# Order of the row picks, one-hots, transpositions and dense weights in a fused CIN and top-layer kernel

**Profiler page.** The page is one execution under the profiler, slowest core; times in us unless marked ns, Lnnn a source line. Parts: engine busy times, 40 slices in busy tenths (PEclk is TensorE's granted clock), DMA queues, the critical chain, the costliest instruction groups (busy, mean ns, idle before and its releaser), DMA issues.

```text
span 480.0 us, 25232 instructions
## 1 busy us (share of the span) xinstructions
PE 434.5 (91%) x11009; PEld 395.6 (82%) x11009; DVE 366.0 (76%) x1460; ACT 292.1 (61%) x791; POOL 301.1 (63%) x311
## 2 busy tenths in 40 slices
PE   3687636798999999999999999999999999999997
PEld 2355526587999999999989898899999999999996
DVE  8979899968887979696949595969788697965000
ACT  2357356453676767585848476666657676859633
POOL 5877787777777777777777777777777770000000
PEclk9798796989999999999999999999999999999999
DMA  8900100412112121212121111211111210000000
GB/s 268 292 14 14 17 10 14 128 39 39 20 20 39 22 39 21 41 18 43 17 44 16 25 35 22 38 22 38 23 37 22 41 19 11 7 9 7 8 8 2
DMA packets 31021, 18.58 MB, mean 39 GB/s; under 512 B 21648, under 2 KB 29760, under 8 KB 30784
## 3 DMA queue, kind: packets, MB, share of 16 engines
q1 hardware_dynamic: 19808, 10.54, 8.0%
q0 software_dynamic: 9728, 5.00, 7.1%
q10 hardware_dynamic: 1376, 1.44, 1.0%
HBM read 15.53 MB, written 0.04 MB: 32 GB/s over the span
## 4 chain that ended last, share of the span: by engine, by line
PE 78%; DVE 12%; issue 1%; ACT 0%; DVEq 0%
PE ps_t L835 28%; PE ps_z L862 22%; PE ps_s L848 10%; PE ps L897 6%; DVE one_hot L396 4%; PE ps L887 3%; PE ps L888 3%; DVE prod L557 2%; DVE prod L563 2%; PE ps L904 2%; PE ps_z L872 1%; DVE late L476 1%; PE ps L885 1%; DVE et L528 1%; PE ps_z L870 1%
## 5 line engine op out<-in xcount | busy, mean ns | idle before, releaser
L382 POOL DMA_INDIRECT gathered<-in_tbl,idx_all x304 | 300.3, 988 | 95.0 <-issue 92.3
L661 ACT ACTIVATE tt<-ps_t 32x96 f32<-32x96 f32 (+5 forms) x528 | 200.6, 380 | 128.9 <-PE ps_t L835 101.1
L835 PE MATMUL ps_t<-bd,prod 64*45 64x54 f32 (+1 forms) x8192 | 160.9, 224 | 16.7 <-issue 11.5
L835 PEld LDWEIGHTS ps_t<-bd,prod 64*64 64x64 f32 (+1 forms) x8192 | 142.8, 134 | 35.2 <-issue 20.9
L862 PE MATMUL ps_z<-tt,cw 128*128 128x128 f32 x928 | 122.1, 281 | 0.7 <-ACT late L725 0.7
L862 PEld LDWEIGHTS ps_z<-tt,cw 128*128 128x128 f32 x928 | 109.8, 192 | 3.9 <-issue 1.3
L557 DVE TENSOR_TENSOR prod<-et,ps_e 128x16 f32<-128x16 f32 (+3 forms) x832 | 94.6, 193 | 0.0
L396 DVE TENSOR_SCALAR one_hot<-ids_b,row_no 125x896 bf16<-125x896 f16 x160 | 94.4, 666 | 0.1
L563 DVE TENSOR_TENSOR prod<-et,ps_e 128x256 f32<-128x256 f32 (+2 forms) x192 | 81.9, 482 | 1.1
L516 DVE TENSOR_REDUCE gathered<-ps_s 128x128 f32<-128x384 f32 (+1 forms) x32 | 16.1, 502 | 62.0 <-PE ps_s L848 62.0
L848 PE MATMUL ps_s<-hot_table,one_hot 125*128 125x96 bf16 x1056 | 53.8, 211 | 9.6 <-DVE one_hot L396 7.3
(11 more groups left out here) (110 smaller groups left out, 220.8 us busy)
## 6 DMA issues: line engine op xcount, KB each, us to landing
gathered<-in_tbl,idx_all POOLq DMA_INDIRECT x304
ids_b<-hot_ids SPq DMA_DIRECT2D x14, 224.0 KB
late<-tt SPq DMA_DIRECT2D x144, 6.5 KB
w2t<-in_w2t SPq DMA_DIRECT2D x2, 832.0 KB, 12.9
tt<-in_hot SPq DMA_DIRECT2D x1, 1120.0 KB, 13.1
late<-in_wt ACTq DMA_DIRECT2D x2, 512.0 KB
gathered<-in_wa SPq DMA_DIRECT2D x1, 840.0 KB, 7.2
tt<-in_wb SPq DMA_DIRECT2D x1, 840.0 KB, 9.1
```

The lines of the kernel that those rows point to most:

```text
L382: pool.indirect_dma_start(out=gathered[:, b, f * DIM:(f + 1) * DIM], out_offset=None, in_=tables[f], in_offset=bass.IndirectOffsetOnAxis(a ...
L661: return nc.scalar.activation(dst, src, ACT.Copy)
L835: last = nc.tensor.matmul(ps_t[n][first:end, u * SIDE:(u + 1) * SIDE, j * COLS:(j + 1) * COLS], prod[h][rows, r - h * HR, BASE[n] + first: ...
```

**Starting point.**

| | before |
|---|---|
| time of three runs | 476.24, 477.3, 480.79 us |
| the profiled execution's own time | 482.34 us |
| its span | 480.0 us |
| mean granted TensorE clock | 0.968 of full speed |
| TensorE matmuls busy | 434.5 us (91%) |
| VectorE busy | 366.0 us (76%) |
| ScalarE busy | 292.1 us (61%) |
| GpSimd busy | 301.1 us (63%) |

**Task.**

```python
e = jnp.stack([tbl_0[ids[:, 0]], ..., tbl_25[ids[:, 25]]], axis=1)      # (2048, 26, 32)
def _cin_layer(x_prev, x0, W, b):
    return jnp.einsum('bik,bjk,hij->bhk', x_prev, x0, W) + b[None, :, None]
x1 = _cin_layer(e, e, W1, b1)                                            # W1 (128, 26, 26)
x2 = _cin_layer(x1, e, W2, b2)                                           # W2 (128, 128, 26)
z = jnp.sum(jnp.concatenate([x1, x2], axis=1), axis=-1)                  # (2048, 256)
h = jnp.concatenate([z, dense_ctx], axis=1)                              # (2048, 272)
h = jnp.maximum(h @ W_top1 + b_top1, 0.0)
h = jnp.maximum(h @ W_top2 + b_top2, 0.0)
y = h @ W_top3
```

**Modification.** The picks for tile 0 follow base matmuls 18 and 25 instead of 12 and 16. The first one-hots are written in two halves with the packed add between them. The dense weights, six VectorE instructions of which top1 is the first user, move from tile 0 to tile 2, and the wait that keeps GpSimd's gathers off their memory moves from tile 2's gathers to tile 4's. In the loop, the first round of picks for tile s + 2 stands after 15 of the 29 pieces of z2 of tile s - 1 and ahead of the third group of triples, the second one after the first triples of tile s + 1. VectorE writes the one-hots of tile s + 2 between the two transpositions of tile s + 1 and places a first round between two products. `IDS_ROW` equals `P`, so nothing follows from it.

```diff
+
+IDS_ROW = P
...
-PICKS_AT = [12, 16]
+PICKS_AT = [18, 25]
...
@@ -376,6 +378,7 @@
                 if t == 2:
 
                     pool.wait_ge(s_base_ps, FIELDS)
+                if t == 4:
                     pool.wait_ge(s_wparts, 5)
                 wait(pool, et_done, 2 * (t - RING + 1))
...
         def _(dve):
-            def one_hots(t):
+            def one_hots(t, chunks=range(HOT_CHUNKS)):
 
                 dve.wait_ge(ids_ready[t % 2], 16 * (t // 2 + 1))
...
-                for c in range(HOT_CHUNKS):
-                    last = nc.vector.tensor_scalar(one_hot[0:HOT_P, c, :, :], ids_b[t % 2][0:HOT_P, :, 0:P],
-                                                   row_no[:, c:c + 1], None, ALU.is_equal)
-                last.then_inc(one_hot_ready, 1)
+                for c in chunks:
+                    last = nc.vector.tensor_scalar(
+                        one_hot[0:HOT_P, c, :, :],
+                        ids_b[t % 2][0:HOT_P, :, 0:IDS_ROW], row_no[:, c:c + 1], None, ALU.is_equal)
+                if chunks[-1] == HOT_CHUNKS - 1:
+                    last.then_inc(one_hot_ready, 1)
...
             dve.wait_ge(s_ids_0, 16)
-            nc.vector.tensor_copy(ids_b[0][:, :, 0:P], ids_0.rearrange("p (j s) -> p j s", s=P)).then_inc(ids_ready[0], 16)
+            nc.vector.tensor_copy(ids_b[0][:, :, 0:IDS_ROW], ids_0.rearrange("p (j s) -> p j s", s=IDS_ROW)).then_inc(ids_ready[0], 16)
             dve.wait_ge(s_row_no, 1)
-            one_hots(0)
+            one_hots(0, range(0, HOT_CHUNKS // 2))
...
             dve.wait_ge(s_pack, 32)
             nc.vector.tensor_tensor(wpack_all, wpack_all, wpack_t, ALU.add).then_inc(s_packed, 1)
+            one_hots(0, range(HOT_CHUNKS // 2, HOT_CHUNKS))
...
@@ -598,7 +604,6 @@
             dve.wait_ge(s_dn_ev, len(DENSE_TURNS))
             products(0, 0, 0)
             place_rows(0, 0)
-            dense_weights()
             dve.wait_ge(s_wz, 32)
             nc.vector.tensor_tensor(wz1[:, :, :], wz1[:, :, :], wz1_t, ALU.add).then_inc(s_wz_added, 1)
...
@@ -631,25 +636,31 @@
                 products(1, 1, n)
             one_hots(2)
             transposed(2, 0)
+            dense_weights()
+            place_rows(2, 0)
             products(2, 0, 0)
-            for n in range(2):
-                place_rows(2, n)
+            place_rows(2, 1)
             transposed(2, 1)
             products(2, 0, 1)
             one_hots(3)
 
             for s in range(2, TILES):
-                for n in range(2):
-                    products(s, 1, n)
+                products(s, 1, 0)
+                if s == 2:
+                    place_rows(3, 0)
+                products(s, 1, 1)
                 if s + 1 < TILES:
-                    for n in range(2):
-                        place_rows(s + 1, n)
-                        transposed(s + 1, n)
+                    place_rows(s + 1, 1)
+                    transposed(s + 1, 0)
                 if s + 2 < TILES:
                     one_hots(s + 2)
                 if s + 1 < TILES:
-                    for n in range(2):
-                        products(s + 1, 0, n)
+                    transposed(s + 1, 1)
+                    products(s + 1, 0, 0)
+                if s + 2 < TILES:
+                    place_rows(s + 2, 0)
+                if s + 1 < TILES:
+                    products(s + 1, 0, 1)
...
             triples(1, GPH, 0)
+            triples(1, GPH, 1)
             pick_rows(2, 0)
-            triples(1, GPH, 1)
             triples(1, GPH + 1, 0)
             pick_rows(2, 1)
             pe.wait_ge(s_cw_ev, len(CW_TURNS))
             z2_part(0, 0, 10)
             triples(1, GPH + 1, 1)
             z2_part(0, 10, N_PIECES)
+            pick_rows(3, 0)
             z1_part(0)
 
+
             for s in range(2, TILES):
-                hot = s + 1 < TILES
                 triples(s, 0, 0)
-                if hot:
-                    pick_rows(s + 1, 0)
+                if s + 1 < TILES:
+                    pick_rows(s + 1, 1)
                 triples(s, 0, 1)
                 top1(s - 2)
                 z2_part(s - 1, 0, 4)
                 triples(s, 1, 0)
-                if hot:
-                    pick_rows(s + 1, 1)
                 z2_part(s - 1, 4, 10)
                 triples(s, 1, 1)
                 z2_part(s - 1, 10, 15)
+                if s + 2 < TILES:
+                    pick_rows(s + 2, 0)
                 triples(s, 2, 0)
                 top2(s - 2)
```

More of the change, by code:

```diff
@@ L179, in build @@
         ids_h = sb("ids_h", [TILES, HOTS * P], f16)
-        ids_b = [sb(f"ids_b{p}", [P, HOTS, P + 2], f16) for p in range(2)]
+        ids_b = [sb(f"ids_b{p}", [P, HOTS, IDS_ROW + 2], f16) for p in range(2)]
         cb_own = sb("cb_own", [P, 2, OWN_BLOCKS, BLOCK])
@@ L307, in spread_ids @@
             wait(queue, one_hot_ready, hot_count(t - 2))
-            queue.dma_start(ids_b[t % 2][:, :, 0:P], ids_d[t:t + 1, :].rearrange("a (j s) -> a j s", s=P)
+            queue.dma_start(ids_b[t % 2][:, :, 0:IDS_ROW], ids_d[t:t + 1, :].rearrange("a (j s) -> a j s", s=IDS_ROW)
                             .partition_broadcast(P).rearrange("p a j s -> p (a j) s")
```

**Forecast.** VectorE was taken to bound 29 to 111 us, TensorE the rest from about 113 us. Gains of 2.3 and 2.0 us less 1.8 us gave 2.5 us, so 474.8 us, range 471.5 to 478.5.

**Effect.** The edit cost 1.3% of the run time.

The changed kernel took 484.79 us (median of 4 runs, 483.76 to 485.18) and the kernel before 478.6 us (median of 4 runs, 476.24 to 480.79): a ratio of 1.0127 with a 95% interval of 1.0069 to 1.0185. It is slower by about 6 us. The two profiled executions lie closer together, 485.14 us (span 482.9) against 482.34 us (span 480.0), since the one of before was slower than its four timed runs. The traces therefore show 3 us of the 6.

The account below looks back on a forecast made before the run.

Parts of the forecast that it names:

- The step that failed first: From about 113 us to the end TensorE works almost without a gap, nothing removed; steady tiles 24.8 us each.
- The gain of the start: Before about 113 us, where VectorE bounds: 2.3 us earlier transposition plus 2.0 us from earlier placing, less 1.8 us.
- The step up to tile 0's second transposition: Base matmuls begin about 2.9 us earlier; the next transposition starts near 35.6 us instead of 37.94, gaining 2.3.
- the stretch from there to the one-hots of tile 3: Dense weights fill VectorE's wait in tile 2; placing at 98.7 us instead of 100.48, about 1.8 to 2 us more.
- The 1.8 us for z1 and the triples: z1 of tile 0 and a first pair of sums now stand behind tile 3's pick; 1.8 us of gain goes back.
- The packed add and the dense weights: On VectorE, the add moves ahead of five of ten comparisons; dense weights, 3.38 us, leave the path into tile 0.
- The half microsecond for the one-hots: One-hots end 0.5 us early; otherwise TensorE waits 0.5 us in each of 13 tiles, about 481 us; over 1% slower 0.08.
- VectorE's saved wait: In steady tiles VectorE loses its wait of about 4 us for picks, freeing an engine that does not bound.

Follow-up runs that it names:

- the new start alone: Tile 0's picks later, packed add between one-hot halves, dense weights in tile 2, with the loop of the kernel before: 479.93 us against 481.74 us, ratio 0.996.
- the loop alone: The kernel before, its start kept, with the changed loop order on TensorE and VectorE: 486.29 us against 481.74 us, ratio 1.0084.

**Why the prediction was wrong.**

**The main cause: TensorE pauses longer inside the triple groups in the new loop.** The prediction was 474.8 us, 2.5 us less than the 477.3 us measured for the kernel before, with a chance of 0.08 for slower by over 1%; the changed kernel took 484.79 us, a ratio of 1.0127 to the kernel before. Put into the old kernel alone, the new loop made it slower by 0.84% (486.29 against 481.74 us), and the new start alone made it faster by 0.4% (479.93 us). A tile's triples run on TensorE as eight groups of 64 small matmuls. In tiles 3 to 13 these groups take 11.25 us more than undisturbed in the kernel before, 15.46 us in the changed one and 16.79 us with the loop alone; from the fourth group of tile 2 to z1 of the last tile the changed kernel needs 352.31 us instead of 349.29. With GpSimd's gathers for tiles 5 to 15 left out of both kernels, the pauses fall to 0.13 and 0.22 us, and the two loops then take the same time within 0.4 us.

**The step that failed first: "From about 113 us to the end TensorE works almost without a gap, and nothing there is removed."** The prediction took a TensorE that is shown busy as one at its rate, and counted the loop as unchanged because it holds the same instructions: a term of zero where the traces show 3.0 us. It was not at its rate: without those gathers the old kernel takes 467.44 instead of 481.74 us and a tile 24.1 us, where the prediction had 24.8 and the mean of tiles 3 to 13 was 25.4 us. The pauses are spread over groups of 64 matmuls, which take up to 2.5 us instead of 1.08, and busy time hardly shows them. The order decides how much of that rate is lost. The change took the picks of four fields (1.8 us) out from between the first two groups and put those of three there (1.2 us), and left 1.5 instead of 2.6 us between the third and fourth group. With five pieces of z2 moved into that last place, and nothing changed on VectorE, the pauses fell to 8.76 us and the time to 479.65 us, 0.9985 of before.

**The gain of the start was there, but the new order gave it all back, not 1.8 us of it.** The start was said to gain 4.3 us, of which 1.8 would go back because z1 of tile 0 and a first group of triples stand behind the first picks of tile 3. VectorE came 2.9 us earlier, not 4.3. The step up to tile 0's second transposition gained 1.5 us and not 2.3 (put at 35.6 us, it was at 36.45, held up by a gather), and the stretch from there to the one-hots of tile 3 gained 1.4 us and not 2.0. With the changed start and the old order, the fourth group of triples of tile 2 starts at 119.08 us against 122.55 us before, a gain of 3.5 us; in the changed kernel it starts at 122.42 us, a gain of 0.1 us in place of the 2.5 forecast. Of the 3.3 us between 119.08 and 122.42 us, 0.6 were there before the two programs differ. The 1.8 us for z1 and the triples came as predicted. A further 1.5 us had no term: TensorE idled 1.92 us for the one-hots (0.32 us in the old order on the changed start), the granted clock then fell to 0.50 (1.2 GHz), and the picks, z1 and triples behind the wait took that much longer. A pause shorter by 0.7 us in the next group took some of it back.

**The packed add and the dense weights were read rightly.** The add started at 11.83 instead of 14.73 us, as predicted. The dense weights, now from 89.96 us on, fit into time that VectorE had spent waiting for the second picks of tile 2 (5.25 us before, 0.43 us now).

**The half microsecond for the one-hots, the way named for a slower result, was not what happened.** That way led to 481 us by waits of 0.5 us for one-hots in each tile. From 124 to 400 us TensorE of the changed kernel waits for no other engine; in tile 4 the one-hots end at 173.56 us and the picks start at 176.08 us. The forecast that VectorE's saved wait would buy nothing held: 62.0 us of waiting for picks became 63.5 us of waiting for triples.

**What stays open.** What the pauses are isn't shown. They need the gathers, they fell when z2 work was put between the groups, and no semaphore is waited for. The run without gathers left out GpSimd's work and the transfers together, so it doesn't say which of the two matters. A triple group is the part of a tile with the most instructions per time (64 matmuls and 64 weight loads in 1.08 us, against 24 instructions in 1.5 us of z2), and the program is itself fetched by DMA during the run (86 packets, 1.41 MB in the profile), so a supply of instructions that gathers delay would fit; no run isolates it. One reading speaks against its simplest form: in the kernel before, a fetch packet between 124 and 400 us takes 1.07 us on average with the gathers and 1.12 us without. Nor is it settled what decides which group pauses: with the first round of picks made of three fields and the second of four, the time stayed (479.13 us) while the fourth group's pauses went from 3.2 to 5.8 us. The sum of pauses in one trace so moves by some 3 us between kernels of equal time; the two kernels with the new loop as changed, at 15.46 and 16.79 us, lie above the two with the old one, at 9.89 and 11.25 us, by more than that. The changed start and loop alone multiply to a ratio of 1.0044, less than 1.0127, though the intervals touch, and the profiled executions show 3 us of the 6; how large the loss is, is less sure than that there is one. Of the 2.1 us by which the changed kernel is still slower without gathers, the traces place 1.0 us in the start.

**What to carry to other kernels.**

A busy engine may still run below its rate: compare the time of one repeated group over the run, or of the same stretch of the program in two kernels, before calling a stretch full. Where many small matmuls come in dense groups beside gathers, as here, the longer operations between the groups may be worth something: moving them elsewhere cost more than the wait that the move took away. A wait that an engine off the critical path loses is no gain. A consumer moved ahead of independent work exposes the wait which that work had covered, and here TensorE's granted clock was also at half for the work right behind it.

**What the runs showed of the hardware.**

- TensorE's small matmuls ran slower while GpSimd's indirect gathers ran, though the view lists no wait of TensorE for a transfer from 124 to 400 us: 304 gathers reduced to 95 took 14.3 us off the kernel before, and the pauses inside groups fell from 11.25 to 0.13 us. The granted clock was 1.00 in both windows from 124 to 400 us.
- The gaps listed inside groups are about 0.3 us each, at irregular places, and most of the pauses lie in the second to fourth group of a tile (9.1 of 11.25 us before, 13.9 of 15.46 us in the changed kernel).
- After idle times of 1.92, 2.79 and 3.63 us behind z2 work, the granted clock fell to 0.50 (1.2 GHz), and the picks of four fields took up to 3.38 us instead of 1.88; after idle times of 0.32 and 1.01 us ahead of the same picks, behind triples, it stayed at 1.00.
- Moving five z2 pieces, 1.2 us of work per tile, took some 1.4% off the changed kernel, by the two ratios to before (1.0127 and 0.9985).
